# An attention kernel on eight cores: score tiles and row-maximum tiles on opposite row halves of the matmul array

**Trace summary.** How to read it: one execution, slowest core, us unless ns; L and a number is a source line. 1 busy time by engine, 2 the same in 40 slices (tenths; PEclk the granted TensorE clock), 3 DMA queues, 4 the chain that set the end, 5 groups by cost and what they waited for, 6 DMA issues and landing times.

```text
span 978.2 us, 12808 instructions; the slowest of 8 cores (974.3 to 978.2 us)
## 1 busy us (share of the span) xinstructions
PE 886.3 (91%) x4908; PEld 419.7 (43%) x4916; DVE 683.0 (70%) x1088; ACT 496.7 (51%) x616; POOL 548.0 (56%) x330
## 2 busy tenths in 40 slices
PE   5999999798899889879989989989899899889897
PEld 2443465343334334324654436554333334333364
DVE  8689367878777777745677865678777777775543
ACT  6466522355455455445646663235455546445532
POOL 8523411589889888853211233119889888887500
PEclk9799999899999999999999999989999999999999
DMA  4000100000000000000000000000000000000001
GB/s 102 1 0 1 44 1 1 1 1 1 1 2 1 1 1 1 2 1 0 17 16 12 0 1 1 1 1 1 1 1 1 1 1 1 1 2 1 1 11 33
DMA packets 3196, 6.45 MB, mean 7 GB/s; under 512 B 1152, under 2 KB 1408, under 8 KB 3072
## 3 DMA queue, kind: packets, MB, share of 16 engines
q1 hardware_dynamic: 2912, 5.60, 2.6%
q10 hardware_dynamic: 224, 0.04, 0.0%
HBM read 3.54 MB, written 2.10 MB: 6 GB/s over the span
## 4 chain that ended last, share of the span: by engine, by line
PE 64%; DVE 28%; ACT 3%; issue 3%; POOL 1%; DMA 0%; another core or an unknown queue 0%; ACTq 0%
PE acc L539 30%; PE work L539 20%; PE ring L539 13%; DVE mx L1301 10%; DVE mx L1346 3%; DVE pc L1391 2%; DVE keys L1594 2%; DVE mx_cols L1316 1%; ACT coarse L1004 1%; ACT probs L1078 1%; DVE y_pad L1408 1%; DVE c_pad L1412 1%; DVE inv L1364 1%; DVE upper_lower L1374 1%; PE acc L847 1%
## 5 line engine op out<-in xcount | busy, mean ns | idle before, releaser
L1078 ACT ACTIVATE probs<-work 128x1024 f32<-128x1024 f32 x320 | 316.2, 1022 | 273.6 <-PE work L539 254.9
L1301 DVE TENSOR_REDUCE mx<-ring 128x1 f32<-128x512 f32 x414 | 272.8, 687 | 106.3 <-PE ring L539 100.6
L481 POOL TENSOR_TENSOR duos<-probs 128x1024 f32<-128x1024 f32 x120 | 282.6, 2355 | 79.6 <-ACT probs L1078 51.9
L539 PE MATMUL acc<-probs,pt_ct 128*64 128x512 f32 x1024 | 260.8, 598 | 3.7 <-ACT probs L1078 2.1
L539 PE MATMUL ring<-keys,qall 128*64 128x512 bf16 (+1 forms) x756 | 168.0, 390 | 14.3 <-DVE mx L1301 7.2
L488 POOL TENSOR_TENSOR quads<-duos 128x512 f32<-128x512 f32 x120 | 158.2, 1318 | 37.4 <-PE acc L539 29.0
L539 PE MATMUL work<-qall,keys 128*64 128x512 bf16 x1024 | 160.9, 387 | 0.0
L539 PEld LDWEIGHTS acc<-probs,pt_ct 128*64 128x64 f32 x1024 | 76.1, 137 | 80.1 <-issue 52.3
L539 PEld LDWEIGHTS ring<-keys,qall 128*64 128x64 bf16 (+1 forms) x764 | 54.1, 109 | 117.0 <-DVE mx L1301 66.5
L539 PEld LDWEIGHTS work<-qall,keys 128*64 128x64 bf16 x1024 | 69.1, 112 | 70.8 <-issue 40.4
L539 PE MATMUL work<-y_pad,w 128*128 128x512 f32 x288 | 89.1, 449 | 2.2 <-DVE y_pad L1399 2.2
(11 more groups left out here) (146 smaller groups left out, 912.0 us busy)
## 6 DMA issues: line engine op xcount, KB each, us to landing
out<-quads SPq DMA_DIRECT2D x16, 128.0 KB, 2.4
x_in<-in_x SPq DMA_DIRECT2D x4, 256.0 KB, 5.2
x_in<-in_x SPq DMA_DIRECT2D x1, 1024.0 KB, 8.7
pc<-in_w_c SPq DMA_DIRECT2D x1, 576.0 KB, 6.0
pc<-in_w_c2p SPq DMA_DIRECT2D x1, 288.0 KB, 6.3
pc<-in_w_c2c SPq DMA_DIRECT2D x1, 288.0 KB, 7.3
idn<-in_ident SPq DMA_DIRECT2D x1, 64.0 KB, 5.8
wi<-in_w_in ACTq DMA_DIRECT2D x1, 32.0 KB, 4.1
```

The source lines that it names most:

```text
L481: nc.gpsimd.tensor_tensor(duos[:, :, :], probs[:, slot:slot + 2, :], probs[:, slot + 2:slot + 4, :], ALU.add).then_inc(duo_ready, 1)
L539: return nc.tensor.matmul(o, a, r, start=start, stop=stop)
L1078: nc.scalar.activation(probs[:, s % 8:s % 8 + 2, :], work[:, s % 4:s % 4 + 2, :], ACT.Exp).then_inc(exp_done, 1)
L1301: v.tensor_reduce(mx[:, par, lt, kc:kc + 1], ring[:, bank, :] if isinstance(bank, int) else bank, AX.X, ALU.max).then_inc(max_done, 1)
```

**Starting point.**

| what | value |
|---|---|
| measured time | 980.4 us |
| profiled execution, its own time | 980.04 us |
| its span | 978.2 us |
| PE busy | 886.3 us (91%) |
| DVE busy | 683.0 us (70%) |
| ACT busy | 496.7 us (51%) |
| POOL busy | 548.0 us (56%) |
| ACT exponential, 128x1024, x320 | 316.2 us, 1022 ns each |
| ACT copy of a ring bank to c_pad, 64x512 | 594 ns each |
| DVE reduction of a max unit, 128x512, from ring or acc | 685 to 688 ns each |

**Task.**

```python
# x: (16, 64, 64, 64) fp32, L = 4096 positions, C = 64 channels
# layer 0: attention over pooled keys (1024), values of 32 channels, residual
beta = softmax(theta^T phi);  x = gamma * w_o @ (g beta^T) + x
# layer 1
p = bn_relu(conv3x3(x, w_pam1))
q = wq @ p + bq;  k = wk @ p + bk          # 8 channels
attn = softmax(q^T k, axis=-1)             # 4096 x 4096, the "large attention"
p = gamma_pa * (wv @ p + bv) @ attn^T + p
p = bn_relu(conv3x3(p, w_pam2))
c = bn_relu(conv3x3(x, w_cam1));  c = cam(c, gamma_ca)     # 64 x 64 channel attention
c = bn_relu(conv3x3(c, w_cam2))
out = w_out @ (p + c) + b_out
```

**Change tried.** Keys and queries of the large attention now take 64 rows: one of the eight pairings of bf16 parts is dropped, and its eight rows hold ones and the maximum. Blocks of 512 keys alternate between rows 0 to 63 and rows 64 to 127, and the queries stand on both halves. A score tile and a max unit are therefore 64x64 matmuls; `unit1` and `units_beside` put behind each score tile a unit on the other row half, six units ahead. `weigh_pair` does its product in four 64x64 matmuls into two banks, which are added afterwards over all partitions. The exponential handles one tile at a time, with three banks for scores and three for units. Two of eight groups (`DUO_GROUPS`) stop after the first addition, so ten slots are summed instead of eight, in a ring of sixteen. The projection of the result gets one matmul more for each chunk.

```diff
-UNIT_TAPS = (9, 12, 15)
+UNIT_TAPS = (2, 10, 16)
+DUO_GROUPS = (2, 5)
+SLOT = [g + sum(d < g for d in DUO_GROUPS) for g in range(GROUPS)]
+SLOTS = GROUPS + len(DUO_GROUPS)
+SLOT_RING = GROUPS + NCH
+AHEAD1 = 6
...
+PE_STEP1 = ("P1 x x p x x x w x w x x w x S x w A x x w T x x w x x w x x w x x w m x x w x x w x x w x x w x x w "
+             "r x x w")
+ACT_STEP1 = "e k e e e e e e e e e e e e e e e e e e e e e y e e e e e e e e r e e"
+DVE_STEP1 = "u u k u u u u u u u u n0 u c u u u n1 u n2 u u n3 u u u u u u u z u y u u f u u u u u"
...
-LEVELS_K, LEVELS_Q = (0, 1, 0, 1, 2, 0, 2, 1), (0, 0, 1, 1, 0, 2, 1, 2)
+LEVELS_K, LEVELS_Q = (0, 0, 1, 0, 1, 2, 0, 2), (0, 0, 0, 1, 1, 0, 2, 1)
...
+        def unit1(n):
+            return n // 8, n % 8 ^ 1
...
+        def units_beside(c, t):
+            n = TILES[1] * c + t + AHEAD1
+            units = range(2 * t, 2 * t + 2) if n < 2 * AHEAD1 else range(n, n + 1)
+            return [(u // TILES[1] + 1, u % TILES[1]) for u in units if u < (NCH - 1) * TILES[1]]
+
+        def score_bank(c, t):
+            return work[:, (c * TILES[1] + t) % 3, :]
+
+        def key_block(kc):
+            h = C * (kc % 2)
+            return keys1[h:h + C, chunk(kc // 2)]
...
+                if g in DUO_GROUPS:
+                    nc.gpsimd.tensor_tensor(slots(c, SLOT[g], 2), *halves, ALU.add).then_inc(duo_ready, 1)
+                    return
...
-                nc.gpsimd.tensor_tensor(q1[C:P, chunk(c)], rest[C:P, c % 2, :], second[C:P, c % 2, :],
-                                        ALU.subtract).then_inc(queries_split, 1)
+                for h in (0, C):
+                    last = nc.gpsimd.tensor_tensor(q1[h:h + C, chunk(c)], rest[C:P, c % 2, :], second[C:P, c % 2, :],
+                                                   ALU.subtract)
+                last.then_inc(queries_split, 1)
...
+            def max_unit(b, c, n):
+                if n == 0:
+                    pe.wait_ge(queries_split, b * NCH + c + 1)
+                ring_free(b, (c, n))
+                lt, kc = unit1(n)
+                halves(ring_bank((c, n)), query_tile(c, lt, kc), key_block(kc)).then_inc(smax_ready, 1)
...
-                    last = mm(mix_bank(c)[0:C, :], proj_p[:, :], pc[:, chunk(c - 1)])
+                    mm(mix_bank(c)[0:C, :], proj_p[:, :], pc[:, chunk(c - 1)], stop=False)
+                    last = mm(mix_bank(c)[0:C, :], proj_v[:, :], normed[:, :], start=False)
...
+            def score_tile(b, c, t):
+                pe.wait_ge(exp_done, exp_no(b, 1, c, t))
+                h, tile = C * (t % 2), pair_tiles(t // 2)[t % 2]
+                own = tile % QT
+                halves(score_bank(c, t), key_block(tile // QT)[:, own * P:(own + 1) * P],
+                       q1[h:h + C, chunk(c)]).then_inc(scores_ready, 1)
...
+                    else:
+                        for h in (0, 1):
+                            r = slice(C * h, C * h + C)
+                            last = mm(acc[o:o + C, h, :], pt_ct[r, pair_tiles(q)[t % 2], 0:C], probs[r, t % 8, :],
+                                      start=first, stop=final)
...
-                for g in range(GROUPS):
+                for g in range(SLOTS):
                     j = 32 * (g % 4)
-                    last = mm(acc[j:j + 32, 1, :], ones[:, :], quads[:, g, :], start=(g < 4), stop=(g >= 4))
+                    last = mm(sum_bank(c)[j:j + 32, :], ones[:, :], slots(c, g)[:, 0, :], start=(g < 4), stop=(g >= SLOTS - 4))
...
+                nc.scalar.activation(probs[:, t % 8, :], score_bank(c, t), ACT.Exp).then_inc(exp_done, 1)
...
-                v.tensor_tensor(wnum[C:P, :], acc[0:C, 0, :], half_num[:, :], ALU.add).then_inc(num_taken, 1)
+                v.tensor_tensor(wnum[:, :], acc[:, 0, :], odd_num, ALU.add).then_inc(num_taken, 1)
```

More of the change, by code:

```diff
@@ L52 @@
 QK_TAP = 1
-UNIT_TAPS = (9, 12, 15)
+UNIT_TAPS = (2, 10, 16)
 GROUPS = TILES[1] // GROUP
+DUO_GROUPS = (2, 5)
+SLOT = [g + sum(d < g for d in DUO_GROUPS) for g in range(GROUPS)]
+SLOTS = GROUPS + len(DUO_GROUPS)
+SLOT_RING = GROUPS + NCH
 PAIRS = (TILES[0] // 2, TILES[1] // 2)
 PAIRS_ALL = (PAIRS[0] + PAIRS[1]) * NCH
+EXPS = (PAIRS[0], TILES[1])
+EXPS_ALL = (EXPS[0] + EXPS[1]) * NCH
+AHEAD1 = 6
 TILES_ALL = (TILES[0] + TILES[1]) * NCH
 STEPS = 2 * NCH
-POOL_QUADS = (NCH - 1) * GROUPS + GROUPS // 2
+POOL_GROUPS = (NCH - 1) * GROUPS + GROUPS // 2
+QUADS = GROUPS - len(DUO_GROUPS)
+EVEN_QUADS = sum(g not in DUO_GROUPS for g in range(0, GROUPS, 2))
+POOL_QUADS = (NCH - 1) * QUADS + EVEN_QUADS
+DVE_QUADS = QUADS - EVEN_QUADS
 AHEAD = 5
@@ new lines @@
+ACT_STEP1 = "e k e e e e e e e e e e e e e e e e e e e e e y e e e e e e e e r e e"
+DVE_STEP1 = "u u k u u u u u u u u n0 u c u u u n1 u n2 u u n3 u u u u u u u z u y u u f u u u u u"
+PE_LAST1 = ("P1 x x p x x x w x w x x w x S x w A x x w T x x w x x w x x w x x w m x x w x x w x x w x x w x x w "
+             "x x w")
+ACT_LAST1 = "e k e e e e e e e e e e e e e e e e e e e e e y e e e e e e e e e e"
+DVE_LAST1 = "k q1 n0 n1 n2 q3 n3 y q5 q7"
+HELD = {'mix': 6, 'sum': 7, 'attn': 2, 'row': 5}
@@ new lines, in plan_ring1, with give @@
+def plan_ring1():
+    last, free_at, plan = {0: None, 1: None, 2: None}, {0: 0, 1: 0, 2: 0}, {}
+    count = used = 0
+    def give(user):
+        nonlocal used
+        bank = min((i for i in last if free_at[i] <= used), key=lambda i: when[i])
+        plan[user] = (bank, last[bank])
+        last[bank], when[bank] = user, used
+        used += 1
+        free_at[bank] = used + HELD.get(user[1], 0) if isinstance(user[1], str) else used
+    when = {i: -3 + i for i in last}
+    for c in range(NCH):
+        for token in (PE_STEP1 if c < NCH - 1 else PE_LAST1).split():
+            t = 0 if token[0] == "P" else t + (token == "x")
+            for _ in range((token == "x") * (2 if c == 0 and t <= AHEAD1 else 1)):
+                if count < (NCH - 1) * TILES[1]:
+                    give((1 + count // TILES[1], count % TILES[1]))
+                    count += 1
+            if token == "m":
+                give((c, "mix"))
+            elif token == "S" and c:
+                give((c - 1, "sum"))
+            elif token == "A" and not c:
+                give((c, "attn"))
+            elif token == "r" and c < NCH - 1:
+                give((c + 1, "row"))
@@ L136, in plan_ring1 @@
     return plan
 RING1 = plan_ring1()
+FIRST_VISITS = {2: (((0, 0), (1, 0)), ((2, 0), (3, 0)))}
+FIRST_VISITS.update({c: (((0, c - 2), (2, c - 3)), ((1, c - 2), (3, c - 3))) for c in range(4, NCH)})
+FIRST_VISITS[3] = (((0, 1), (1, 1)),)
+FIRST_VISITS[4] = (((0, 2), (2, 1)), ((1, 2), (3, 1)))
+FIRST_VISITS[NCH - 1] += (((2, NCH - 3), (3, NCH - 3)),)
+FIRST_LATE = tuple((lt, kc) for kc in (NCH - 2, NCH - 1) for lt in range(QT))
+FIRST_ORDER = tuple(u for c in range(2, NCH) for visit in FIRST_VISITS[c] for u in visit) + FIRST_LATE
@@ L325, in pair_no, with exp_no, group_no @@
             return b * PAIRS_ALL + c * PAIRS[layer] + (layer * NCH * PAIRS[0] + q)
+        def exp_no(b, layer, c, k):
+            return b * EXPS_ALL + c * EXPS[layer] + (layer * NCH * EXPS[0] + k)
+        def group_no(b, c, g):
+            return b * POOL_GROUPS + c * GROUPS + (g if c < NCH - 1 else (g + 1) // 2)
         def quad_no(b, c, g):
-            return b * POOL_QUADS + c * GROUPS + (g if c < NCH - 1 else (g + 1) // 2)
+            some = range(0, g, 1 if c < NCH - 1 else 2)
+            return b * POOL_QUADS + c * QUADS + sum(i not in DUO_GROUPS for i in some)
         def step_no(b, layer, c):
@@ L409, in _ @@
                     sp.wait_ge(y0_ready, duet_no(b, NCH // 2))
-                    sp.dma_start(x_in[0:C, :], x[b + 1]).then_inc(x_loaded, 16)
+                    for i in range(X_PARTS):
+                        if i >= X_PARTS // 2:
+                            done = (i - X_PARTS // 2 + 1) * (NCH // 2) - 1
+                            sp.wait_ge(exp_done, exp_no(b, 1, done, EXPS[1] + 2))
+                        sp.dma_start(x_in[0:C, i * part:(i + 1) * part], x[b + 1, :, i * part:(i + 1) * part])\
+                            .then_inc(x_part_in[i], 16)
                 for k in range(NCH // 2):
@@ L549, in halves, with query_tile, ring_free @@
                 return last
[L551 to L556, removed]
+            def query_tile(c, lt, kc):
+                h = C * (kc % 2)
+                return q1[h:h + C, c * CHUNK + lt * P:c * CHUNK + (lt + 1) * P]
+            def ring_free(b, user):
+                c, kind = RING1[user][1] or (0, None)
+                if kind == "sum":
+                    pe.wait_ge(total_taken, b * NCH + c + 1)
+                elif kind == "attn":
+                    pe.wait_ge(cam_w_ready, b + 1)
+                elif kind == "mix":
+                    pe.wait_ge(mix_split, mix_no(b, c) + 1)
+                elif kind == "row":
+                    pe.wait_ge(row_in, step_no(b, 1, c) + 1)
+                elif kind is not None:
```

(119 more changed lines are left out.)

278 lines of the change are left out of this document (129 added, 149 removed).

**Effect.** Change in run time: -2.7%.

The changed kernel takes 954.1 us (median of four runs, 953.6 to 963.7) against 980.4 us: a ratio of 0.9726 (95% interval 0.9709 to 0.9743), 26 us faster. The forecast was 908 us with a range of 884 to 942 us. Ratios here leave out executions in which one die ran at a lower clock; where a run's median includes such ones, the profiled execution's own time is given.

A forecast was written before the change was run, and what follows sets the result against it. TensorE was taken to set the pace before, then three engines at 26 to 27 us. Fourteen steps, each 5.2 us shorter, save 73 us, smaller terms about cancelling: 980 - 73 = 907, rounded to 908 us, range 884 to 942.

The forecast's parts named there:

- save 73 us: Large attention: fourteen steps with units, each 5.2 us shorter, take 73 us off the kernel's 980 us.
- hid the 32 units behind the score tiles: TensorE in a step: each score tile shares its time with a unit, 32 x 0.22 = 7.0 us less.
- left a weigh pair at 0.86 us: TensorE: a weigh pair stays at 0.86 us, as four quarter-size matmuls side by side.
- the forecast said 26.5: TensorE's step falls to about 26.5 us, extra rounds for sums and projection, each about 0.86 us, included.
- The way to a slower kernel: Weigh pairs not side by side take 1.72 us, 14 us more a step, about 1,080 us; chance of slower 0.07.
- 26.7 us a step: GpSimd's work in a large-attention step becomes 8 x 2.354 + 6 x 1.314 = 26.7 us.
- the forecast said 22: ScalarE's step comes to 22 us, by an estimate of 0.6 us for a 512-wide exponential.
- DVE stays near 26: VectorE's work in a large-attention step stays near 26 us, from 26.0 before.
- 2.7 us of gaps put on top of the longest engine: Three engines at 26 to 27 us will not run without gaps; before, TensorE lost 2.7 us in a step.
- a step of 29.3 us: Large attention: steps of about 29.3 us, 5.2 less than the step of about 34.5 us before.
- The clock was taken as full: The matmul engine was read as running at full granted clock in the kernel before.
- The step without units: Two steps without units lose about 1.5 us each to sums and finer exponentials; paired first units give about that back.

**Why the prediction was right about the matmuls and wrong about the time.**

A step here is the work on one chunk of 512 queries in the large attention. In it a score tile is the product of 128 keys with the chunk's queries, a unit one of the 32 products from which VectorE takes the next chunk's row maximum, and a weigh pair the product of two tiles' exponentials with the features. The ten steps are the first five that could be measured whole in each of the two images.

**The main cause.** The change was to save 73 us and saved 26 (980.4 to 954.1 us), because VectorE's part of the chain grew while TensorE's shrank. In a step at full clock VectorE held 9.6 of 34.7 us of the chain before and holds 14.3 of 32.6 us now, its max reductions first and a held-up subtraction second; TensorE's part fell from about 24 to 16 us. With the reductions reading half the columns (and the exponential scaled to allow it) the changed kernel took 909.1 us, 45 us less; the same edit in the kernel before gave 12 us (967.7). With short reductions on both sides the change gives 59 us.

**How the matmuls overlap was forecast rightly.** The forecast hid the 32 units behind the score tiles and left a weigh pair at 0.86 us. In the trace two score tiles, two units and a weigh pair take 1.29 us, and the pair still 0.86 as four products side by side. Sixteen times 1.29, and 2.7 us for ten sums, 1.9 for the projection, 0.6 for totals and the row, are 25.8 us; the forecast said 26.5. But the forecast scaled TensorE's busy time, and that fell by less than the 5.3 us taken off: from 32.1 to 29.0 us a step, and with short reductions on both sides from 31.6 to 27.6. The way to a slower kernel, a weigh pair of 1.72 us, did not occur. The Trainium skill says in TensorEngine Tiling (Array Packing), "Key Properties", that tiles operate independently and can load weights and multiply in parallel; by that rule the trace agrees, with a score tile and a unit of opposite halves starting at the same 720.93 us.

**GpSimd was forecast rightly, and its total is not the limit.** 26.7 us a step were forecast, 26.8 measured, and it still waits for exponentials. ScalarE has 20.3 us; the forecast said 22, though its own figures (18.1 us, sixteen exponentials of 1.022 us replaced by 32 of 0.6) give 21. The 512-wide exponential takes 598 ns, as estimated.

**The step that failed: "DVE stays near 26", and 2.7 us of gaps put on top of the longest engine.** The forecast made a step of 29.3 us out of engines at 26 to 27 us each and the gaps that TensorE had before. At full clock the step takes 32.6 us, 5.1 us more than VectorE's 27.5 us of work. With the slower clock in seven of them the ten steps take 337 us instead of 293, which is 44 of the 46 us between forecast and result; the misses elsewhere nearly cancel. The forecast took TensorE, with 64% of the chain of the kernel before, to set the pace, and left out that VectorE held 28% of that chain. VectorE's work isn't spread evenly either. In the first 10 us of a step the matmul engine also sums the exponentials, and VectorE is busy for 7.5 of 10.3 us; in the next 18 us VectorE has normalisation, the splits of the projection, and a unit with every tile, and is busy for 16.3 of 17.7 us. A likely reason that the first part can't help the second is that each unit is now tied to a score tile with only three banks between them; no run varied the tie or the banks, so this is argued and not shown. With short reductions the step is 29.95 us, near the forecast's 29.3, though VectorE still holds 3.8 us of its chain, 2.4 of them in a multiplication that a GpSimd addition holds up.

**What was not forecast at all: an operation of four columns that costs 24 us of the kernel.** The subtraction that ends the row maximum reads two SBUF operands. It took 2.32 us in the changed kernel, because it began 0.07 us behind the start of a GpSimd addition of 2.35 us and ended 0.04 us behind its end. Moved forward by one max unit, with nothing else changed, it took 0.18 us, and the kernel 929.8 us; replaced by a reduction of one operand, the kernel took 925 us. The row matmuls, which write the negated maximum, wait for it, and behind them in order the next score tiles: the matmul engine stood still for 1.59 us there, and in the runs without the hold-up that wait is gone. The Trainium skill has the rule in SBUF — State Buffer, "Who interferes with whom": a VectorE instruction with two SBUF inputs contends with a GpSimd instruction that reads SBUF, and the contention is a lock. By that rule the trace agrees: wherever the subtraction was held, it ended 0.03 to 0.04 us behind the GpSimd addition. The gains don't add up: with the reductions short, replacing the subtraction as well changed nothing (909.2 against 909.1 us), as it had become short (0.39 us) and left the chain.

**The clock was taken as full, and was not.** The forecast read 1.00 off a window of the kernel before. Seven of ten steps on the slowest core of the changed kernel hold a stretch of 3.4 us at half of full speed (1.2 of 2.4 GHz), and take 34.2 instead of 32.6 us: 7 x 1.6 = 11 us. The stretches begin about 1.5 us behind the row matmuls, the end of the matmul engine's wait for the subtraction, and come back at the same place of the next step. Steps with the same wait but without the fall exist too, three in the changed kernel, so the wait alone doesn't fix it. In the four runs in which the wait was gone (shorter reductions, the subtraction moved, replaced, or both edits together), none of the ten steps has such a stretch on any core. That the wait causes the fall fits all runs, but no run changed it by itself. Of the 24 us that moving the subtraction gave, about 11 thus came with the clock, and about 14 from ten steps that are 1.4 us shorter at full clock (32.6 to 31.2 us).

**The step without units** was forecast 1.5 us longer and came out 3.5 us shorter, 28.2 us instead of 31.7 or 31.8. Of this about 1.4 us is clock: on cores of the kernel before where no stretch of half clock falls into it, it takes 30.3 us. The last step with units fell from 33.5 to 30.2 us; since units now run six tiles ahead, 24 of the 32 are left between its ends, where there were 28. These two steps gave 13.8 us in the two images together, the ten steps only 9.8 us, where the forecast had 52. What made the two shorter, earlier units and exponentials by single tiles among the candidates, wasn't taken apart.

**What to carry to other kernels.**

When a change shortens the engine on the chain, lay the other engines' work out along the step, not as a sum over it: an engine at 27 us of 33 can be the limit for half of the step and have time to spare in the rest. Read the whole row of the chain before the change: an engine that holds 28% of it does not shrink with the one that holds 64%. Look at every VectorE operation with two SBUF operands on the chain, however small, for GpSimd work that may be under way when it comes: moving one such operation by one place was worth 24 us here, nearly as much as the whole change. When it comes relative to the other engine is part of its cost, so after each larger change the few small operations at step ends deserve a second look in the trace.

**What the runs showed of the hardware that was not expected.**

- A subtraction of 128x4 elements takes 0.18 us between two GpSimd additions and 2.32 us behind the start of one; the multiplication of 128x512 elements takes 0.68 us alone and up to 2.40 us, and when held it ends 0.55 us behind the GpSimd operation that holds it. The profile counts all of this as busy time of VectorE.
- Where the matmul engine waits for little, two score tiles, two units and a weigh pair take 1.29 us, whether a unit stands on the other row half than the score tile ahead of it or on the same one. The kernels' equal times (954.1 and 954.3 us) are no measure of this, as steps and clock differ by some 5 us each way.
- The matmul engine's clock fell to half for 3.4 us after waits of no more than 1.6 us, in an engine that was busy for 29 of 32.6 us; in the changed kernel this came back at the same place of step after step, for 1.6 us each time.
